# Last batch: which groups of tiles have their middle inside the attention, and which among the first up products

## Chip, cores and metric

The kernel runs on one core of a Trainium2 chip. The metric is the device time of one launch in microseconds, taken as the median of several runs. The kernel before was timed three times: 832.84 us median, 830.18 to 834.52. One further execution was recorded by the profiler.

## What is computed

The reference turns four batches of 544 tokens with 64 channels through a tokenizer, a first attention with a relative bias, and a second block. The second block is what matters here:

```
h = rmsnorm(x, ln1_w)
y = causal attention of 4 heads (head size 16, 2 key heads) of h
x = x + y @ wo.T
flat = rmsnorm(x, ln2_w)
probs = softmax(flat @ router_w.T)           # 8 experts, the best 2 kept and rescaled
out = sum over e of weights[:, e] * ((silu(flat @ w1[e].T) * (flat @ w3[e].T)) @ w2[e].T)
result = x + out
```

Below, the *middle* is all that lies between the attention's output and the experts' input: the product with `wo`, the residual, the second norm, and the router.

## The kernel before

A batch has 544 tokens, that is eight tiles of 128 tokens and one of 32 (tile 8). The eight experts' hidden rows (8 times 170) lie one after the other as eleven blocks of 128 rows (NC is 11, the last block has 80).

**Order.** There is no scheduler at run time. ORDER is one list of steps written out by hand (lines 156 to 261). Each engine walks through this list and issues its own part of every step, so the list is the queue order of TensorE (PE), ScalarE (ACT), VectorE (DVE), GpSimd (POOL) and SyncE (SP) alike. An engine that waits in one step holds back all its later steps. `place(main, (steps, places))` (line 146) puts side steps ahead of the main steps with the given numbers; `after(i, ...)` (line 254) counts from the step behind O2 of tile i.

**Second attention of the last batch.** A2 takes the tiles from 8 down to 0, in a pipeline of three tiles: S2 of tile i (scores for the maxima, DVE reduces them, L1443), E2 of tile i+1 (scores again, transposed; ACT takes the exponentials, L1088) and V2 of tile i+2 (product with the values, L894), then X2 (L902) turns the output back and O2 (L1488, L1490) divides it on DVE. Tile i needs the keys of tiles 0 to i, so the steps get shorter towards tile 0.

**Middle of the last batch.** It is done in three groups of three tiles. `group(2)` is tiles 6 to 8, `group(1)` tiles 3 to 5, `group(0)` tiles 0 to 2. Its seven steps are:

- aosplit2: ACT casts the attention output to bf16 (L1018), DVE subtracts for the low part (L1313)
- turn4: PE transposes (L693), ACT copies (L1024)
- wo: PE products (L708, L709), DVE adds the residual (L1506; tile 8 has its own, L1509)
- rmsa: ACT squares (L1034), DVE takes the mean (L1307, L1308, L1558), POOL multiplies by the gain (L1265), takes the power -1/2 (L1161) and adds up the base (L1271)
- rmsb: DVE multiplies (L1563), ACT casts (L1018), DVE subtracts (L1313)
- turn5: PE transposes (L693), ACT copies into ht_m (L1024)
- router: PE products (L912), DVE copies, takes the maximum and subtracts (L1571 to L1579), ACT takes the exponential (L1113)

**Experts.** MOE is 33 steps up(t, c): three chunks t of tokens, eleven blocks c. In the last batch chunk 0 is tiles 6 to 8 (288 columns), chunk 1 tiles 3 to 5, chunk 2 tiles 0 to 2 (384 columns each). An up step is four matmuls (L931, L932), a Silu on ACT (L1121) and a product on DVE (L1628) that frees the pair of banks. In chunk 0 there are three pairs, from the first up of chunk 1 on two. The first up of chunk 1 uses the banks of the last up of chunk 0. With chunk 1 and 2 the down products of the chunk before (L949) go along; DVE works out the gates of all tiles in the first four steps of chunk 1 (lines 1590 to 1608, called at 1632), so all three routers must be done by then.

Exp and Silu need different tables on ACT, and a table load stands in ACT's queue directly before the activation that needs it.

Before the change, group 2 stands in the attention behind O2 of tile 6, group 1 behind O2 of tile 3 (the attention's tail), and group 0 among the up steps of chunk 0.

Of the kernel before, what the change touches and what calls it, by code (L numbers as in the profile page):

```python
# [26 lines left out]
B, C, TIME, V = 4, 64, 128, 64  # L27
# [118 lines left out]
def place(main, *sides):  # L146

    at = [(n, -1, n, e) for n, e in enumerate(main)]
    for c, (steps, places) in enumerate(sides):
        assert len(steps) == len(places)  # L150
        at += [(n - 0.5, c, k, e) for k, (e, n) in enumerate(zip(steps, places))]
    return [e for *_, e in sorted(at, key=lambda a: a[:3])]
# [12 lines left out]
MOE = [[("up", t, c)] for t in range(3) for c in range(NC)]  # L165
MOE_END = [[("down", m) for m in range(a, a + 3)] for a in range(0, 3 * NC, 3)]
# [9 lines left out]
def attention_order(one, two, late=0):  # L176

    def tile1(k):  # L180
        return k - late if one and 0 <= k - late < NT else None

    def tile2(k):
        return A2_TILES[k] if two and 0 <= k < NT else None

    def step(kind, i, *part):
        return [(kind, i, *part)] if i is not None else []

    def parts(kind, i, groups, *head):
        return [(kind, i, *head, n) for n in range(len(groups(i)))] if i is not None else []  # L190

    out = []
    for k in range(NT + 2 + late):
        i0, i1, i2, j0, j1, j2 = tile2(k), tile2(k - 1), tile2(k - 2), tile1(k), tile1(k - 1), tile1(k - 2)
        scores = sum((parts("S2", i0, a2_s, h) for h in range(heads(i0 or 0))), []) + parts("S1", j0, a1_s)
        e2 = [parts("E2", i1, a2_k, h) if h < heads(i1 or 0) else [] for h in range(NH)]
        t2 = step("T2", i1) if i1 is not None and heads(i1) == NH else []
        v2, v1, e1 = parts("V2", i2, a2_k), parts("V1", j2, a1_k), parts("E1", j1, a1_k)
        if i1 is not None:
            rest = (v2 + t2 + step("X2", i2) + step("T1", j1) + spread(e2[0] + e2[1] + e2[2], v1)  # L200
                    + step("O1", j2) + step("O2", i2) + spread(e2[3], e1))
        else:
            rest = v1 + step("T1", j1) + step("O1", j2) + v2 + step("X2", i2) + step("O2", i2) + e1
        out += spread(rest, scores) if scores and rest else rest + scores
    return [[s] for s in out]
# [3 lines left out]
A1, A2, A12 = (attention_order(*k) for k in ((True, False), (False, True), (True, True, A1_LATE)))  # L209
# [21 lines left out]
def of_pass(b, steps):  # L231


    return [[(e[0], 0 if e[0] in SETUP else b + SHIFT.get(e[0], 0)) + e[1:] for e in s] for s in steps]


ORDER = of_pass(-2, [[("fold", 0)], [("w2blocks", 0)], [("rel", 0)]] + TOK_X + place(TOK_HEAD + TOK_TAIL, (BIAS, BIAS_AT)))
# [11 lines left out]
def group(t):  # L249

    return [[(e[0], 2 + t)] for s in Y_MID for e in s[:1]]


def after(i, *later):

    n = A2.index([("O2", i)]) + 1
    return [n + k for k in later]


ORDER += of_pass(B - 1, place(A2, (group(2), after(6, 2, 5, 8, 11, 19, 22, 25)), (group(1), after(3, 2, 4, 7, 9, 17, 19, 21)))  # L260
                 + place(MOE + MOE_END, (group(0), [1, 2, 3, 4, 7, 8, 9])))


MIDDLE = {e[0] for s in Y_MID for e in s}
# [1459 lines left out]
```

## Time and profile before

| what | value |
|---|---|
| median of 3 runs | 832.84 us |
| profiled execution, its own time | 836.48 us |
| its span | 834.7 us |
| busy over the span: PE, DVE, ACT, POOL | 669.3 us (80%), 505.9 us (61%), 343.5 us (41%), 134.5 us (16%) |
| last batch, second attention, from the first exponentials of tile 8 | about 711 us to 770 us |
| last batch, chunk 0 of the up products | 770.22 us to 784.5 us |
| last batch, the rest | 784.5 us to 834.7 us |

PE is the busiest engine, but its matmuls overlap one another in the profile, so its share says less than the waits ahead of its instructions do. An idle time in brackets in the rows below is that of the engine named, and the name behind the arrow is the instruction that ended it.

Times within the profile are microseconds from the start of its span. The profiled execution has 1.78 us around its span and is 3.64 us above the median of the runs, within one run's scatter of it. Differences are worked out within the profile and then put on the median.

### The profile page before, as it was taken

How to read it: one execution, taken by the hardware profiler on the slowest of the kernel's cores; microseconds unless marked ns; L12 is line 12 of the kernel's file. 1: busy time of each engine (PE TensorE's matmuls, PEld its weight loads, DVE VectorE, ACT ScalarE, POOL GpSimd, SP SyncE). 2: the span in 40 equal slices, each digit the busy share in tenths (PEclk: the TensorE clock that was granted, in tenths of full speed). 3: DMA queues.
4: the chain of work that ended last, by engine and by line, in shares of the span. 5: the costliest groups of instructions: out<-in, count | busy, mean ns of one | idle time of the engine just before them, and what ended most of it. 6: DMA issues, size and time to landing. Idle time of an engine off the chain costs nothing.

```text
span 834.7 us, 17460 instructions
## 1 busy us (share of the span) xinstructions
PE 669.3 (80%) x6924; PEld 496.2 (59%) x6941; DVE 505.9 (61%) x1247; ACT 343.5 (41%) x785; POOL 134.5 (16%) x249
## 2 busy tenths in 40 slices
PE   2559984577999788888999787888998689886787
PEld 2237863355776557655776556755786478554566
DVE  1533446655534588876534598776544888754566
ACT  0142333365533435455532435455543343455521
POOL 5300025000102133000102133000112130011000
PEclk9857996589998879999998899999999899987899
DMA  7560005000000500000000000000000000000000
GB/s 144 127 109 1 2 1 103 1 2 3 2 1 18 87 2 1 11 5 3 2 2 1 1 2 1 11 6 2 2 2 2 0 1 11 6 2 2 1 1 13
DMA packets 23932, 14.36 MB, mean 17 GB/s; under 512 B 14510, under 2 KB 23726, under 8 KB 23854
## 3 DMA queue, kind: packets, MB, share of 16 engines
q1 hardware_dynamic: 23246, 12.72, 8.1%
q8 instruction: 56, 0.92, 0.4%
q10 hardware_dynamic: 608, 0.55, 0.2%
q14 instruction: 22, 0.18, 0.1%
HBM read 12.18 MB, written 1.09 MB: 16 GB/s over the span
## 4 chain that ended last, share of the span: by engine, by line
PE 54%; DVE 22%; ACT 14%; issue 6%; POOL 2%; DMA 2%; SPq 1%; ACTq 0%; DVEq 0%; POOLq 0%
PE bank L805 8%; PE bank L949 7%; ACT pt L1088 6%; PE bank L894 5%; DVE hid L1628 4%; PE bank L875 3%; PE bank L673 3%; PE bank L787 3%; PE bank L834 3%; PE bank L931 3%; PE bank L932 2%; PE bank L793 2%; PE bank L788 2%; DVE gsum L1618 2%; PE bank L764 2%
## 5 line engine op out<-in xcount | busy, mean ns | idle before, releaser
L1443 DVE TENSOR_REDUCE pmax<-bank 128x1 f32<-128x512 f32 (+14 forms) x252 | 133.8, 541 | 102.0 <-PE bank L837 56.2
L1088 ACT ACTIVATE pt<-bank 128x512 f32<-128x512 f32 (+5 forms) x308 | 137.4, 484 | 113.9 <-PE bank L793 33.7
L931 PE MATMUL bank<-ht_m,wt_hi 128*128 128x384 bf16 (+3 forms) x264 | 89.7, 346 | 35.2 <-DVE hid L1628 34.4
L949 PE MATMUL bank<-w2s,hid 128*128 128x128 f32 (+4 forms) x792 | 108.8, 281 | 0.6 <-DVE hid L1628 0.6
L949 PEld LDWEIGHTS bank<-w2s,hid 128*128 128x128 f32 (+2 forms) x792 | 102.7, 191 | 8.3 <-issue 3.1
L1121 ACT ACTIVATE silu<-bank 128x384 f32<-128x384 f32 (+2 forms) x132 | 59.4, 464 | 103.8 <-PE bank L932 103.5
L805 PE MATMUL bank<-v,pt 128*128 128x65 f32 (+3 forms) x648 | 88.8, 280 | 5.7 <-ACT pt L1088 5.7
L1628 DVE TENSOR_TENSOR hid<-bank,silu 128x384 f32<-128x384 f32 (+2 forms) x132 | 66.0, 519 | 38.8 <-ACT silu L1121 38.2
L932 PE MATMUL bank<-ht_m,wt_lo 128*128 128x384 bf16 (+3 forms) x264 | 88.9, 343 | 0.0
L805 PEld LDWEIGHTS bank<-v,pt 128*128 128x128 f32 (+3 forms) x648 | 78.9, 187 | 15.4 <-issue 5.0
L875 PE MATMUL bank<-fqm,fk 128*128 128x128 bf16 x576 | 62.9, 224 | 16.7 <-ACT pt L1088 14.9
L1452 DVE CUSTOM_DVE_ANT_0 bank<-bank,relq 128x384 f32<-128x384 f32 (+6 forms) x60 | 33.4, 556 | 63.6 <-PE bank L764 63.5
L787 PE MATMUL bank<-qt,kt 128*128 128x128 bf16 (+1 forms) x324 | 63.6, 227 | 5.6 <-ACT pt L1088 4.1
L834 PE MATMUL bank<-fk,fq 128*128 128x384 bf16 (+5 forms) x183 | 62.0, 343 | 5.6 <-DVE pmax L1443 5.6
L931 PEld LDWEIGHTS bank<-ht_m,wt_hi 128*128 128x128 bf16 (+1 forms) x264 | 29.1, 110 | 59.2 <-DVE hid L1628 46.8
L788 PE MATMUL bank<-qm,kt 128*128 128x128 bf16 (+1 forms) x324 | 63.3, 226 | 0.0
L875 PEld LDWEIGHTS bank<-fqm,fk 128*128 128x128 bf16 x576 | 39.5, 100 | 39.5 <-issue 27.4
L894 PE MATMUL bank<-pt,vf 128*32 128x128 f32 (+2 forms) x1440 | 47.2, 263 | 11.9 <-ACT pt L1088 10.2
L1200 POOL TENSOR_SCALAR fqb<-rmax 128x4 bf16<-128x4 f32 x32 | 7.9, 246 | 272.5 <-DVE rmax L1482 272.5
L787 PEld LDWEIGHTS bank<-qt,kt 128*128 128x128 bf16 x324 | 33.2, 103 | 22.3 <-issue 11.5
L894 PEld LDWEIGHTS bank<-pt,vf 128*32 128x32 f32 (+1 forms) x1440 | 33.3, 110 | 20.2 <-issue 13.6
L793 PE MATMUL bank<-flipb,rel_hi 128*128 128x128 bf16 (+1 forms) x180 | 38.3, 225 | 0.0
(245 smaller groups left out, 1251.0 us busy)
## 6 DMA issues: line engine op xcount, KB each, us to landing
xs<-in_x SPq DMA_DIRECT2D x8, 1024.0 KB, 10.8
hid<-in_w SPq DMA_DIRECT2D x4, 320.0 KB
pt<-bias_ext SPq DMA_DIRECT2D x1, 576.0 KB, 4.0
out_dram<-res SPq DMA_DIRECT2D x3, 192.0 KB, 2.3
hid<-in_w SPq DMA_DIRECT2D x1, 340.0 KB, 6.5
hid<-in_tok_w SPq DMA_DIRECT2D x4, 72.0 KB
const<-in_const ACTq DMA_DIRECT2D x1, 212.5 KB, 3.1
pt<-in_const ACTq DMA_DIRECT2D x1, 192.0 KB, 4.4
```

Source lines behind the costliest of these rows:

```text
L787: nc.tensor.matmul(o, kt1[:, P * j:P * j + kw], qt[:, q0:q0 + w], start=True, stop=False)
L788: last = nc.tensor.matmul(o, kt2[:, P * j:P * j + kw], qm[:, q0:q0 + w], start=False, stop=(j > i))
L805: last = nc.tensor.matmul(bank[5][0:w, 0:C + 1], pt[0:kw, g % PT_RING, w * jj:w * jj + w], v1[0:kw, j, :], start=(j == 0), stop=(j == NT - 1))
L834: last = nc.tensor.matmul(dst[0:w, 0:k1 - k0], fq[:, h // 2, q0:q0 + w], fk[:, h % 2, k0:k1], start=True, stop=not diag)
L875: last = nc.tensor.matmul(o, fk[:, h % 2, P * j:P * j + kw], fqm[:, h // 2, q0:q0 + w], start=True, stop=(j < i))
L894: last = nc.tensor.matmul(bank[4][32 * h:32 * h + 32, 0:w], vf[0:kw, j, h % 2, :], pt[0:kw, g % PT_RING, q:q + w], start=(j == 0), stop=(j ...
L931: nc.tensor.matmul(dst, wt(wt_hi, first + c, r), ht_m[:, a:z], start=True, stop=False)
L932: last = nc.tensor.matmul(dst, wt(wt_lo, first + c, r), ht_m[:, a:z], start=False, stop=True)
L949: last = nc.tensor.matmul(dst[0:w, C * e0:C * (e0 + ne)], hid[0:r, t % 2, c, q0:q0 + w], w2s[0:r, C * blk:C * (blk + ne)], start=(c == 0), ...
L1088: nc.scalar.activation(pt[0:kw, g % PT_RING, 0:m * w], bank[plan.exp_bank[g]][0:kw, 0:m * w], ACT.Exp, scale=scale_).then_inc(s_exp, 1)
L1443: nc.vector.tensor_reduce(parts[:, n:n + 1], bank[g % 2][0:w, 0:cols[1] - cols[0]], AX.X, ALU.max).then_inc(s_red, 1)
L1628: nc.vector.tensor_tensor(hid[0:r, t % 2, c, 0:z - a], bank[2 * pair(n) + 1][0:r, 0:z - a], silu[0:r, n % 3, 0:z - a], ALU.mult).then_inc( ...
```

## The change

The three groups move one place on. Group 2 now has its steps in the tail of the attention, behind O2 of tile 3, where group 1 was, most of them one step earlier. Group 1 has its steps among the up products of chunk 0, ahead of those of group 0: its cast and transposes stand ahead of the very first up step. The last steps of group 0 move one up step back. Nothing else is changed, and no instruction is added or removed.

```
-ORDER += of_pass(B - 1, place(A2, (group(2), after(6, 2, 5, 8, 11, 19, 22, 25)), (group(1), after(3, 2, 4, 7, 9, 17, 19, 21)))
-                 + place(MOE + MOE_END, (group(0), [1, 2, 3, 4, 7, 8, 9])))
+ORDER += of_pass(B - 1, place(A2, (group(2), after(3, 1, 4, 7, 9, 16, 18, 20)))
+                 + place(MOE + MOE_END, (group(1), [0, 0, 1, 1, 4, 5, 10]), (group(0), [1, 2, 3, 4, 8, 9, 10])))
```

The order that results around the first up steps (the number after a middle step is the group):

```
before: O2 of tile 0, up 0, aosplit2 0, up 1, turn4 0, up 2, wo 0, up 3, rmsa 0, up 4, up 5, up 6,
        rmsb 0, up 7, turn5 0, up 8, router 0, up 9, up 10
after:  O2 of tile 0, aosplit2 1, turn4 1, up 0, wo 1, rmsa 1, aosplit2 0, up 1, turn4 0, up 2, wo 0,
        up 3, rmsb 1, rmsa 0, up 4, turn5 1, up 5, up 6, up 7, rmsb 0, up 8, turn5 0, up 9,
        router 1, router 0, up 10
```

## Rows read from the trace of the kernel before

**Rows 1.** Timeline, X2 of tiles 7 to 2, then 0: start, duration, engine, line, what.

```profile
727.06 0.33 PE L902 MATMUL bank<-const,ot 128*128 128x128 f32 x1
...
733.93 0.33 PE L902 MATMUL bank<-const,ot 128*128 128x128 f32 x1
...
740.64 0.33 PE L902 MATMUL bank<-const,ot 128*128 128x128 f32 x1
...
749.80 0.42 PE L902 MATMUL bank<-const,ot 128*128 128x128 f32 x1
...
755.50 0.33 PE L902 MATMUL bank<-const,ot 128*128 128x128 f32 x1
...
759.49 0.33 PE L902 MATMUL bank<-const,ot 128*128 128x128 f32 x1
...
769.95 0.48 PE L902 MATMUL bank<-const,ot 128*128 128x128 f32 x1 [0.38 <-ACT ot L1109]
```

**Rows 2.** Timeline, group 2's norm inside the attention; in brackets idle time and releaser.

```profile
744.68 0.35 DVE L1563 TENSOR_TENSOR qkv_y<-qkv_y,stat_y 128x192 f32<-128x192 f32 x1
...
745.06 0.35 ACT L1018 CAST hl_y<-qkv_y 128x192 bf16<-128x192 f32 x1 [1.27 <-DVE qkv_y L1563]
...
746.05 1.27 PE L894 MATMUL bank<-pt,vf 128*32 128x128 f32 x32 [2.01 <-ACT pt L1088]
```

**Rows 3.** Windows: stretch, length, busy PE, PEld, DVE, ACT, POOL, granted clock, DMA.

```profile
748.00:752.00 4.00, 4.00 (x38) 2.93 (x37) 1.87 (x7) 2.21 (x6) 0.00 (x0) 0.50 0.00 0
...
776.00:780.00 4.00, 2.01 (x16) 0.97 (x15) 2.94 (x9) 1.92 (x7) 1.44 (x2) 1.00 0.01 2
```

**Rows 4.** Windows, chunk 0 of the last batch, same columns.

```profile
770.00:784.50 14.50, 8.98 (x63) 5.42 (x63) 7.72 (x24) 9.98 (x20) 2.03 (x3) 0.85 0.00 1
```

**Rows 5.** Timeline, first up steps and group 0's first steps.

```profile
769.91 1.28 ACT L1121 ACT_TABLE_LOAD   x1
...
770.22 0.45 PE L931 MATMUL bank<-ht_m,wt_hi 128*128 128x288 bf16 x1
770.46 0.45 PE L932 MATMUL bank<-ht_m,wt_lo 128*128 128x288 bf16 x1
...
770.68 0.23 DVE L1490 TENSOR_TENSOR qkv_y<-bank,rec 128x64 f32<-128x64 f32 x1
...
771.42 0.41 ACT L1121 ACTIVATE silu<-bank 128x288 f32<-128x288 f32 x1 [0.23 <-PE bank L932]
771.73 0.34 ACT L1018 CAST hl_y<-qkv_y 128x192 bf16<-128x192 f32 x1
771.87 0.46 DVE L1628 TENSOR_TENSOR hid<-bank,silu 128x288 f32<-128x288 f32 x1 [0.96 <-ACT silu L1121]
...
772.24 0.35 DVE L1313 TENSOR_TENSOR hl_y<-qkv_y,hl_y 128x192 bf16<-128x192 f32 x1
...
772.65 0.50 PE L693 MATMUL bank<-identb,hl_y 128*128 128x128 bf16 x3 [0.30 <-DVE hl_y L1313]
...
773.18 0.48 ACT L1024 COPY ht_y<-bank 128x384 bf16<-128x384 bf16 x1 [0.39 <-PE bank L693]
...
775.35 0.36 ACT L1034 ACTIVATE sq<-x 128x192 f32<-128x192 f32 x1
...
775.74 0.35 DVE L1307 TENSOR_REDUCE stat_y<-sq 128x3 f32<-128x192 f32 x1
...
776.13 0.17 DVE L1308 TENSOR_SCALAR stat_y<-stat_y 128x3 f32<-128x3 f32 x1
```

**Rows 6.** Timeline, end of chunk 0: the router's exponential and its table loads.

```profile
779.94 0.41 ACT L1121 ACTIVATE silu<-bank 128x288 f32<-128x288 f32 x1
...
780.37 1.28 ACT L1113 ACT_TABLE_LOAD   x1
...
781.90 1.28 ACT L1121 ACT_TABLE_LOAD   x1
...
784.51 0.50 PE L931 MATMUL bank<-ht_m,wt_hi 128*128 128x384 bf16 x1 [3.23 <-DVE hid L1628]
```

## The prediction

> **What bounds the kernel now.** I read the page first and then, since the edit touches only the last batch's second attention and its first chunk of up products, three views of that stretch: where X2 of each tile starts, what the engines wait for in between, and the granted clock in windows. The attention is a chain PE to ACT to PE: the exponentials of a tile must be done before its product with the values starts. Seen from X2 to X2 [rows 1] its steps take 6.87, 6.71, 9.16, 5.70 and 3.99 us, with 7, 6, 5, 4 and 3 tiles of keys. The work falls steadily with the keys, so the third of these is out of line: it holds group 2's norm. The reader is to see there [rows 2] that ACT sits idle for 1.27 us, since group 2's cast stands in its queue ahead of two exponentials and waits for DVE's product (L1563), and that PE in turn sits idle for 2.01 us ahead of the values' product. Behind that stall the granted clock is 0.50, that is 1.2 of 2.4 GHz, from 748 to 752 us [rows 3].
>
> Chunk 0 of the up products is another matter. In its 14.5 us PE is busy for 8.98, DVE for 7.72 and ACT for 9.98 [rows 4], of which 3.84 are three table loads of 1.28 [rows 5, 6]. No engine is full; what bounds it is the order in which each queue waits for the others. The last wait of the chunk is PE's 3.23 us [rows 6]: the exponential of the router costs two table loads in a row ahead of the last two Silus, and the first up of chunk 1 needs the last product of chunk 0.
>
> **Part 1, group 2 leaves the middle of the attention (gain).** Two clean steps, 6.87 us at 7 tiles and 3.99 us at 3 [rows 1], give 0.72 us for a tile of keys. On that line the steps at 6, 5 and 4 tiles would take 6.15, 5.43 and 4.71 us. They took 6.71, 9.16 and 5.70: 0.56, 3.73 and 0.99 us too much. I take the sum, **-5.3 us**. The last part of it is the low clock alone, since that step holds no middle work. The lower end is the first step and PE's stall alone, 0.56 + 2.01 = 2.6 us, if the slow clock comes anyway. The upper end is 6.5 us, if the curve bends under the line between its ends by 0.4 us a step. I take the line, as the clock was full ahead of the stall and is full again later [rows 3].
>
> **Part 2, the tail gets group 2 for group 1.** The same kinds of instructions, less wide by a quarter (288 columns for 384), in nearly the same places. X2 of tile 2 to X2 of tile 0 takes 10.46 us now [rows 1]. The cast moves ahead of the last exponential of tile 2 and can hold it back by its 0.35 us; the narrower copies give back some 0.15. Everything else of the tail stays late for the same reasons. I take **+0.2 us**, between -0.4 and +0.8.
>
> **Part 3, group 1 goes into chunk 0 (cost).** It adds no DMA and moves nothing past a DMA: SP's next step is in the down products. POOL's three instructions a group stand alone on POOL there. What counts are the queues of ACT, DVE and PE. I walk through the new order with durations of [rows 5]:
>
> - *First Silu.* Transposes of group 1 now stand ahead of the first up step. They need DVE's subtraction, which stands behind O2 of tile 0 (done at 770.91): 770.9 + 0.35 subtraction + 0.5 transposes + 0.5 copy on ACT = 772.35. The load of the Silu table used to start at 769.91 and lay under PE's first products. A load stands directly before its activation, so it now stands behind that copy: 772.35 + 1.28 = 773.65, where the first Silu started at 771.42. **2.2 us late.**
> - *Second to fourth Silu.* Behind the first: Silu 0.41, product on DVE 0.46, residual 0.35, square 0.36, cast of group 0 0.34. The second Silu starts at about 775.7. On DVE the mean of group 1 (0.35 and two of 0.17) stands before group 0's subtraction, which ends near 776.5; PE's transposes wait for that, and the third up behind them. PE will be at the low clock by then, as it was at the start of the chunk (0.24 us from one 288-column product to the next [rows 5], so 0.96 for an up step). The third Silu starts near 778.0, the fourth near 779.3.
> - *Fifth Silu.* It stands behind the cast of group 1's norm and the square of group 0, and these behind DVE's residual, fourth product and norm product: near 781.3.
> - *Sixth to ninth.* DVE's mean of group 0, the transposes of group 1 and their copy come first, then three steps, then the norm of group 0: the ninth starts near 786.4 at the low clock and 784.7 at the full one, where it was 779.94 [rows 6].
> - *End.* The tenth Silu now comes ahead of the table loads, which saves 0.4, but two routers stand one behind the other on DVE (four small steps each), 0.5 to 0.7 us more than one. The number of loads stays at two, as the two exponentials are neighbours. The first up of chunk 1 starts at 792.6 at the low clock throughout and at 790.0 at the full one, against 784.51 [rows 6]: +8.1 or +5.5 us.
>
> The ends are thus: at least the 2.2 us of the first Silu, if all that follows fitted into the 4.5 us in which ACT is idle (14.5 - 9.98 [rows 4]) and which the group's 2.2 us of ACT work would not fill; at most 8.1 us. PE had the full clock from 776 to 780 us [rows 3], after some 4 us with hardly a pause; in the new order it pauses for over 2 us behind the second up. I expect it to recover for part of the chunk and take the middle of 5.5 and 8.1, **+6.8 us**. From there on nothing changes: the gates stand where they did, and chunk 1 and 2 have their columns ready.
>
> **On the table load.** A load takes 1.28 us [rows 6]; between the end of the first one there (781.65) and the start of the second (781.90) lie 0.25 us, in which the exponential itself runs. The Trainium skill, page ScalarE: Activation LUTs, section What ACT_TABLE_LOAD costs, has about 2.66 us for every switch, a drain of 1.38 included. By that the exposed load would make part 3 dearer by 1.4 us and the total +3.1 instead of +1.7. The trace does not agree: no drain of that length fits between the two rows, and the row's 1.28 us is used.
>
> **Sum.** -5.3 + 0.2 + 6.8 = +1.7 us. The profiled execution has 834.7 us of span and 1.78 around it, 836.48 us, and would come to 838.2. The median of the runs is 3.64 us below that execution, so I put the difference on the median: 832.84 + 1.7 = **834.5 us**. About 0.5% (4.2 us) is what a measurement of this kernel can tell from no change, so the forecast is no change.
>
> **Rivals.**
>
> *Faster: the chunk's pauses take the group in.* For it: ACT and DVE are idle for 4.5 and 6.8 us of the chunk [rows 4], and PE ends it with 3.23 us of waiting [rows 6]. Against it: those pauses are waits of in-order queues, and a second group lengthens each of them. Price: the first Silu's 2.2 us, of which the later steps catch up 1.0, so +1.2; with the attention at -6.0 the total is -6.0 + 0.2 + 1.2 = -4.6, 828.2 us. It decides if the ninth Silu starts less than 2 us later than now, counted from X2 of tile 0.
>
> *Slower: PE stays at 1.2 GHz through chunk 0 and into chunk 1.* For it: after 2 us of pause the clock was low at 748 us although PE was busy all of those 4 us [rows 3], and the new order has several such pauses. Against it: the clock came back within chunk 0 before. Price: the upper end of part 3, +8.1, and two further steps of chunk 1 at half clock. There the four 384-column products take 1.28 us at the low clock (0.32 each by the ratio of columns to the 0.24 of [rows 5]) and 0.64 at the full one, and six down products about as much again: 1.3 us a step, 2.6 for two. Total -5.3 + 0.2 + 8.1 + 2.6 = +5.6, 838.4 us. It decides if the windows show 0.50 at the end of chunk 0. The Trainium skill, page TensorE: Matmul & The Clock Gate, section What's actually happening, says "the default state is throttled, and activity releases the throttle"; by that rule an order that thins out PE's work is paid twice. The rows bear the direction out, not the size.
>
> *Slower: the attention does not get what is expected.* If the long step was the low clock's and not the queue's doing, or another wait takes the stall's place (the exponentials then wait for PE), part 1 gives its lower end, 2.6: -2.6 + 0.2 + 6.8 = +4.4, 837.2 us. ACT's 1.27 us behind L1563 speak against it.
>
> **Chances.** Forecast (no change within 0.5%) 0.48; pauses take the group in 0.17; low clock into chunk 1 0.25; attention gains little 0.10. So faster 0.17, same 0.48, slower 0.35. The range runs from 829.0 to 840.0: below, it leaves out the end of the first rival where everything falls well; above, it takes in both slower cases and some 1.5 us of scatter of the median. The forecast's own range is 831 to 837.
>
> **What would show it.** X2 of tile 5 to X2 of tile 4 at 5.4 us in place of 9.16, with no wait of ACT for L1563 and clock 1.00; the step behind it at 4.7. In chunk 0 the load of the Silu table behind the copy into ht_y, the first Silu 3.7 us behind the start of X2 of tile 0 (now 1.47), the ninth 15 to 16.5 us behind it (now 9.99), the first up of chunk 1 20.0 to 22.6 (now 14.56). The prediction is wrong if the attention gains under 4 or over 6.5 us, if chunk 0 grows by under 5 us, or if something behind chunk 0 changes.

## The result

The changed kernel takes 837.45 us (median of 19 runs, 834.59 to 839.39) against 833.05 us before (19 runs, 827.38 to 836.03). The ratio is 1.0057, with a 95% interval of 1.0041 to 1.0073: by this ratio the change costs 4.7 us, between 3.4 and 6.1 (the two medians as they stand are 4.40 us apart). The forecast was +1.7 us, 834.5 us, and "no change within 0.5%". The measured time lies within the stated range of 829 to 840 us, but the measured change, 0.57%, lies just beyond the 0.5%, and the whole interval lies on the slower side, from 0.41 to 0.73%. (A correction to the description ahead of the prediction: a batch has 1056 tokens, eight tiles of 128 and one of 32, not 544.)

The profiled execution took 836.27 us, with a span of 834.4 us. The part of the program that was not changed, from the start to X2 of tile 8, took 716.3 us in it and 719.7 us in the one before. In eleven further profiles, of kernels that all share this part, it lay between 714.5 and 718.8 us, so it scatters by itself. So I compare from X2 of tile 8 on: 118.13 us against 115.03, **+3.10 us**.

The timeline of the changed kernel, X2 of tiles 6 to 0 (start, duration, engine, line), answers to [rows 1]:

```profile
730.53 0.33 PE L902 MATMUL bank<-const,ot 128*128 128x128 f32 x1
...
736.45 0.33 PE L902 MATMUL bank<-const,ot 128*128 128x128 f32 x1
...
742.67 0.33 PE L902 MATMUL bank<-const,ot 128*128 128x128 f32 x1
...
747.18 0.33 PE L902 MATMUL bank<-const,ot 128*128 128x128 f32 x1
...
751.54 0.28 PE L902 MATMUL bank<-const,ot 128*128 128x128 f32 x1
...
756.92 0.42 PE L902 MATMUL bank<-const,ot 128*128 128x128 f32 x1
...
762.04 0.48 PE L902 MATMUL bank<-const,ot 128*128 128x128 f32 x1 [0.38 <-ACT ot L1109]
```

The steps from X2 to X2 are 5.92, 6.22, 4.51, 4.36, 5.38 and 5.12 us. The first three had 6.71, 9.16 and 5.70: the attention gained 4.92 us. The last three together take 14.86 for 14.45 us: the tail lost 0.41.

Then chunk 0, answering to [rows 5]. The reader is to follow how the load of the Silu table, which used to start ahead of PE's first up product, now waits behind the copy of the transposes:

```profile
762.77 0.23 DVE L1490 TENSOR_TENSOR qkv_y<-bank,rec 128x64 f32<-128x64 f32 x1
762.91 0.35 DVE L1313 TENSOR_TENSOR hl_y<-qkv_y,hl_y 128x192 bf16<-128x192 f32 x1
763.32 0.50 PE L693 MATMUL bank<-identb,hl_y 128*128 128x128 bf16 x3 [0.80 <-DVE hl_y L1313]
763.61 0.45 PE L931 MATMUL bank<-ht_m,wt_hi 128*128 128x288 bf16 x1
763.85 0.45 PE L932 MATMUL bank<-ht_m,wt_lo 128*128 128x288 bf16 x1
763.86 0.48 ACT L1024 COPY ht_y<-bank 128x384 bf16<-128x384 bf16 x1 [1.62 <-PE bank L693]
...
764.35 1.28 ACT L1121 ACT_TABLE_LOAD   x1
...
765.65 0.41 ACT L1121 ACTIVATE silu<-bank 128x288 f32<-128x288 f32 x1
766.09 0.46 DVE L1628 TENSOR_TENSOR hid<-bank,silu 128x288 f32<-128x288 f32 x1 [2.83 <-ACT silu L1121]
766.46 0.35 DVE L1506 TENSOR_TENSOR x<-bank,xl 128x192 f32<-128x192 f32 x1
```

The end of the chunk, answering to [rows 6]: both exponentials lie between one pair of loads, and PE waits 3.78 us for the last product:

```profile
779.81 1.28 ACT L1113 ACT_TABLE_LOAD   x1
...
781.10 0.22 ACT L1113 ACTIVATE gate_e<-gate_l 128x24 f32<-128x24 f32 x1
...
781.62 0.22 ACT L1113 ACTIVATE gate_e<-gate_l 128x24 f32<-128x24 f32 x1 [0.30 <-DVE gate_l L1579]
781.86 1.28 ACT L1121 ACT_TABLE_LOAD   x1
783.16 0.41 ACT L1121 ACTIVATE silu<-bank 80x288 f32<-80x288 f32 x1
783.60 0.45 DVE L1628 TENSOR_TENSOR hid<-bank,silu 80x288 f32<-80x288 f32 x1 [2.01 <-ACT silu L1121]
784.11 0.50 PE L931 MATMUL bank<-ht_m,wt_hi 128*128 128x384 bf16 x1 [3.78 <-DVE hid L1628]
```

Chunk 0, from X2 of tile 0 to the first up of chunk 1, takes 22.07 us where it took 14.56: +7.51. What follows takes 50.29 us for 50.19. The sum is -4.92 + 0.41 + 7.51 + 0.10 = +3.10 us.

The windows of the changed kernel (stretch, length, busy PE, PEld, DVE, ACT, POOL, granted clock, DMA) show what the chunk ran at. In the first two, 6 to 14 us behind X2 of tile 0, the clock is 0.50, the 1.2 GHz level, where before it was 1.00 from 6 to 10 us behind it [rows 3]. Over the whole chunk its mean is 0.58, where it was 0.85 [rows 4]:

```profile
768.00:772.00 4.00, 3.68 (x21) 2.23 (x21) 1.81 (x7) 1.30 (x3) 2.07 (x3) 0.50 0.00 0
772.00:776.00 4.00, 2.93 (x15) 1.92 (x15) 2.04 (x8) 2.21 (x6) 1.43 (x2) 0.50 0.00 0
776.00:780.00 4.00, 2.88 (x28) 1.87 (x27) 2.12 (x6) 2.15 (x6) 0.00 (x0) 0.84 0.01 2
```

### The profile page after: what moved, and what is told of

The parts are those of the page before. It is cut to its first block, busy times and chain, and to the rows that moved or that the text cites. A ratio compares the mean times of both kernels' runs of the same rounds, so it can differ in the third digit from the quotient of the medians.

```text
span 834.4 us, 17477 instructions
## 1 busy us (share of the span) xinstructions
PE 671.9 (81%) x6941; PEld 495.1 (59%) x6941; DVE 506.7 (61%) x1247; ACT 342.9 (41%) x785; POOL 134.2 (16%) x249
## 4 chain that ended last, share of the span: by engine, by line
PE 53%; DVE 22%; ACT 13%; issue 6%; DMA 2%; POOL 2%; SPq 1%; ACTq 0%; DVEq 0%; POOLq 0%
PE bank L805 8%; PE bank L949 7%; ACT pt L1088 6%; PE bank L894 5%; DVE hid L1628 4%; PE bank L875 3%; PE bank L931 3%; PE bank L787 3%; PE bank L834 3%; PE bank L932 3%; PE bank L673 2%; PE bank L793 2%; PE bank L788 2%; DVE gsum L1618 2%; PE bank L763 2%
## 5 line engine op out<-in xcount | busy, mean ns | idle before, releaser
L931 PE MATMUL bank<-ht_m,wt_hi 128*128 128x384 bf16 (+3 forms) x264 | 93.3, 358 | 34.1 <-DVE hid L1628 33.3
L932 PE MATMUL bank<-ht_m,wt_lo 128*128 128x384 bf16 (+3 forms) x264 | 92.4, 355 | 0.0
L875 PE MATMUL bank<-fqm,fk 128*128 128x128 bf16 x576 | 61.9, 222 | 16.9 <-ACT pt L1088 14.8
L834 PE MATMUL bank<-fk,fq 128*128 128x512 bf16 (+5 forms) x192 | 64.9, 342 | 6.2 <-DVE pmax L1443 6.2
```

What stands on the lines that cost most here:

```text
L834: last = nc.tensor.matmul(dst[0:w, 0:k1 - k0], fq[:, h // 2, q0:q0 + w], fk[:, h % 2, k0:k1], start=True, stop=not diag)
L875: last = nc.tensor.matmul(o, fk[:, h % 2, P * j:P * j + kw], fqm[:, h // 2, q0:q0 + w], start=True, stop=(j < i))
L931: nc.tensor.matmul(dst, wt(wt_hi, first + c, r), ht_m[:, a:z], start=True, stop=False)
L932: last = nc.tensor.matmul(dst, wt(wt_lo, first + c, r), ht_m[:, a:z], start=False, stop=True)
```

## The experiments

All ratios are to the kernel before, run beside it on the same chip. Kernels 6 and 7 have a single execution each (836.80 and 830.64 us), and so no ratio. "Stretch" is X2 of tile 8 to the end of the span, "chunk 0" is X2 of tile 0 to the first up of chunk 1, "middle" is the three steps from X2 of tile 6 to X2 of tile 3, "tail" the three from there to X2 of tile 0; all from one profile each.

| kernel | middle | tail | chunk 0 | rest | stretch | ratio, 95% interval |
|---|---|---|---|---|---|---|
| before | 21.57 | 14.45 | 14.56 | 50.19 | 115.03 | |
| before again (5) | 21.57 | 14.45 | 14.55 | 50.14 | 114.97 | 0.9988 (0.9962 to 1.0013) |
| changed | 16.65 | 14.86 | 22.07 | 50.29 | 118.13 | 1.0057 (1.0041 to 1.0073) |
| changed again (9) | 16.65 | 14.88 | 22.06 | 50.18 | 118.03 | 1.0052 (1.0033 to 1.0072) |
| 1: group 1 behind up 0 | 16.65 | 14.79 | 21.95 | 50.42 | 118.07 | 1.0055 (1.0040 to 1.0070) |
| 2: chunk's part alone | 21.76 | 10.05 | 21.75 | 50.22 | 118.04 | 1.0041 (1.0024 to 1.0057) |
| 3: attention's part alone | 16.65 | 19.01 | 14.58 | 50.25 | 114.75 | 1.0010 (0.9995 to 1.0026) |
| 4: norm later | 17.74 | 14.45 | 14.70 | 50.20 | 111.35 | 0.9975 (0.9959 to 0.9992) |
| 6: PE kept busy | 16.65 | 14.79 | 19.50 | 50.82 | 116.02 | |
| 10: the same, timed | 16.65 | 14.79 | 19.51 | 49.98 | 115.19 | 1.0015 (0.9998 to 1.0033) |
| 7: no Exp table | 16.65 | 14.90 | 18.08 | 50.25 | 114.14 | |
| 8: group 1 split | 17.73 | 10.61 | 16.41 | 49.03 | 108.04 | 0.9934 (0.9907 to 0.9961) |
| 11: the same, routers later | 17.74 | 10.60 | 16.56 | 49.04 | 108.20 | 0.9919 (0.9897 to 0.9941) |

The same steps in the same order repeat within 0.2 us from profile to profile, and the chunk too unless the clock differs, so one profile tells the parts apart although whole executions scatter by up to 9 us.

**1: is the exposed table load what the start costs?** In the changed kernel:

```
-(group(1), [0, 0, 1, 1, 4, 5, 10])
+(group(1), [1, 1, 1, 1, 4, 5, 10])
```

> The changed kernel, with group 1's first four steps behind the first up step instead of around it. My theory (the Silu table load is exposed behind the copy of group 1's transposes, and PE's first up waits for O2 of tile 0): the first Silu is again about 1.5 us behind the start of X2 of tile 0 (3.61 us in the changed kernel), and the first up of chunk 1 about 21 us behind it (22.07), so 1 to 2 us less in all. Rival (the chunk's later waits absorb the start): the first up of chunk 1 stays at 22.0 us behind X2 of tile 0 and the total is unchanged.

The first Silu came back to 1.47 us behind X2 of tile 0 (762.73), and nothing was won: the first up of chunk 1 came at 21.95 us for 22.07. The timeline of this kernel on ACT shows why:

```profile
762.69 1.28 ACT L1121 ACT_TABLE_LOAD   x1
...
764.20 0.41 ACT L1121 ACTIVATE silu<-bank 128x288 f32<-128x288 f32 x1 [0.23 <-PE bank L932]
...
765.96 0.48 ACT L1024 COPY ht_y<-bank 128x384 bf16<-128x384 bf16 x1 [1.11 <-PE bank L693]
...
767.43 0.36 ACT L1034 ACTIVATE sq<-x 128x192 f32<-128x192 f32 x1 [0.99 <-DVE x L1506]
...
768.00 0.41 ACT L1121 ACTIVATE silu<-bank 128x288 f32<-128x288 f32 x1
```

The second Silu starts 5.27 us behind X2 (5.32 in the changed kernel). In front of it in ACT's queue stand the copy, the square and the cast, and the square waits for group 1's transposes, product and residual, one behind the other. That chain sets the second Silu, wherever the first one is. My theory fell: in the changed kernel the load is exposed, but costs nothing of its own, as without it a chain of the same length sets the second Silu.

**2: the chunk's part alone.** In the changed kernel:

```
-place(A2, (group(2), after(3, 1, 4, 7, 9, 16, 18, 20)))
+place(A2, (group(2), after(6, 2, 5, 8, 11, 19, 22, 25)))
```

> Group 2 stays in the middle of the attention as before; groups 1 and 0 run in chunk 0 as in the changed kernel; the tail has no group. Theory: the cost of chunk 0 does not depend on the attention: 22 us from X2 of tile 0 to the first up of chunk 1; the middle step (X2 of tile 5 to X2 of tile 4) takes 9.2 us again; the tail (X2 of tile 2 to X2 of tile 0, 10.5 us) shrinks to about 8 us. Against the kernel before +7.5 - 2.5 = +5 us. Rival (chunk 0 is dear because the clock comes in low from the tail): with a tail without group 2 the clock is full at its start and the chunk takes 19 us or less.

The chunk takes 21.75 us although the clock comes in full. Windows of this kernel, ahead of X2 of tile 0 (764.33) and behind it:

```profile
756.00:764.00 8.00, 5.43 (x86) 3.37 (x83) 2.75 (x13) 4.30 (x15) 0.91 (x4) 1.00 0.00 1
766.00:778.00 12.00, 8.64 (x49) 5.21 (x47) 5.29 (x18) 6.43 (x15) 4.08 (x6) 0.50 0.00 0
```

The rival fell: the clock is lost within this order of the chunk, also where it came in full. Over the whole stretch the chunk's part alone costs 3.0 us, where +5 was expected. The tail without a group takes 6.07 us from X2 of tile 2 to X2 of tile 0, where it takes 10.46 with one: less than the 8 us expected. A group in the tail costs 4.4 us.

**3: the attention's part alone.** The kernel before, with group 2 moved as in the change and group 1 left in the tail:

```
-(group(2), after(6, 2, 5, 8, 11, 19, 22, 25)), (group(1), after(3, 2, 4, 7, 9, 17, 19, 21))
+(group(2), after(3, 1, 4, 7, 9, 16, 18, 20)), (group(1), after(3, 2, 4, 7, 9, 17, 19, 21))
```

> Groups 2 and 1 both in the attention's tail, chunk 0 as in the kernel before. Theory: the middle steps are as short as in the changed kernel (5.9, 6.2 and 4.5 us where before had 6.7, 9.2 and 5.7), chunk 0 is back at 14.6 us, and what is left is the second group's cost in the tail, 2 to 4 us on 10.5: in total -3 to 0 us against before. Rival (the tail cannot hide anything, as every engine there waits in a chain): tail +5 us or more, total above before.

The middle steps are exactly those of the changed kernel and the chunk is that of before. The second group costs 19.01 - 14.45 = 4.56 us in the tail, a little over the 2 to 4 us expected and under the rival's 5. The stretch is 0.3 us shorter than before, the ratio not to be told from 1. So the attention's gain of 4.9 us is real, and a second group in the tail takes nearly all of it back.

**4: is the long step the queue's doing?** In the kernel before, group 2's norm goes two places on, its second transposes three, its router four:

```
-group(2), after(6, 2, 5, 8, 11, 19, 22, 25)
+group(2), after(6, 2, 5, 8, 11, 21, 25, 29)
```

> The kernel before, with group 2's rmsb behind the last two exponentials of tile 4 in every queue (21 for 19), turn5 and router 3 and 4 steps later. Theory (the long step is the queue order: the cast waits for L1563 ahead of two exponentials): the step from X2 of tile 5 to X2 of tile 4 falls from 9.2 to 6.5 us or less, PE's 2.0 us of waiting and the clock of 0.50 behind it go, in total -2.5 to -4 us against before, and so faster than the changed kernel by 7. Rival (the group's work as such costs that time, wherever it stands in the middle): the step stays at 8 us or more, or the next one grows by what this one loses.

Group 2's cast now stands behind the last two exponentials of tile 4. Timeline of this kernel, the norm and PE's product with the values, answering to [rows 2]:

```profile
742.16 0.35 DVE L1563 TENSOR_TENSOR qkv_y<-qkv_y,stat_y 128x192 f32<-128x192 f32 x1
...
742.55 0.35 ACT L1018 CAST hl_y<-qkv_y 128x192 bf16<-128x192 f32 x1 [0.40 <-DVE qkv_y L1563]
```

```profile
742.12 1.08 PE L894 MATMUL bank<-pt,vf 128*32 128x128 f32 x32 [0.60 <-ACT pt L1088]
```

PE's wait falls from 2.01 to 0.60 us. The clock is 1.00 from 2.5 us ahead of X2 of tile 4 to 5.5 us behind it, where before it was 0.50 from 1.8 us ahead of that X2 to 2.2 us behind it [rows 3]:

```profile
738.12 0.33 PE L902 MATMUL bank<-const,ot 128*128 128x128 f32 x1
...
744.49 0.28 PE L902 MATMUL bank<-const,ot 128*128 128x128 f32 x1
```

```profile
742.00:746.00 4.00, 3.88 (x74) 2.99 (x75) 2.27 (x9) 2.21 (x7) 0.53 (x3) 1.00 0.00 0
746.00:750.00 4.00, 2.96 (x56) 2.15 (x54) 2.43 (x9) 2.06 (x6) 0.45 (x2) 1.00 0.02 4
```

The steps are 6.71, 6.37 and 4.66 us, the stretch is 3.7 us shorter than before, and the ratio says faster by 0.7 to 3.4 us. The same group in nearly the same place costs 17.74 - 16.65 = 1.1 us in this order and 4.9 us in the one before. The wait and the clock went together here, so their shares of the 3.8 us are not told apart.

**5: the kernel before again.** No edit.

> The kernel before once more under a new name. If the kernels differ only in the last batch's middle, its stretch from X2 of tile 8 to the end of the span is 115.0 us again and its ratio to itself 1.000. Rival (the changed kernels lose about 1.3 us outside that stretch, since the measured +4.4 us stands against +3.1 us in it): this kernel's start to X2 of tile 8 is shorter by 1 us or more than the 716.3 to 718.3 us of the five others, or its stretch is 114 us or less.

The stretch is 114.97 us, as expected, and the start takes 718.8 us, so the rival finds nothing. But the executions of this kernel run from 827.9 to 835.9 us, and its two profiled ones (836.48 and 835.58) lie 3.2 to 3.6 us above its medians, while those of the changed kernel (836.27 and 838.17) lie within 1.2 us of theirs. So the profiles, which say +3.1 us, may show before from its longer executions; that would account for the 4.7 us of the ratio. The other runs fit this: in 1, 3, 4, 8, 9 and 10 the ratio gives 1.1 to 1.6 us more than the stretch does, in both directions of change (experiment 4: -2.1 for -3.7), though in 2 it is 0.4 and in 11 0.1. The executions of before under 831 us had a mean granted clock of 0.91, those above 835 us mostly 0.90. Where in the kernel they save the time was not shown.

**6 and 10: what does PE's low clock cost?** In the changed kernel's `turn`, products that nobody reads are put into PE's waits, into the bank that the transposes then overwrite. Eight stand ahead of group 0's first transposes, four ahead of the second ones of each group:

```
+if b == B - 1 and at in (2, 3) and (name, at) != ("turn4", 3):
+    f, _ = job(name, b, at)
+    for _ in range(8 if name == "turn4" else 4):
+        nc.tensor.matmul(f[:, 0:TOK - 2 * CW], wt(wt_hi, W_ONE, P), ht_m[:, 2 * CW:TOK], start=True, stop=True)
```

> The changed kernel with products that nobody reads put into PE's waits in chunk 0 (8 ahead of group 0's first transposes, 4 ahead of each second ones, 288 columns each), so that PE pauses less. Theory (about a third of chunk 0's cost is the 1.2 GHz clock): the granted clock is full from about 3 to 4 us after the first up step and the first up of chunk 1 comes at 20 to 21 us behind X2 of tile 0 instead of 22.07. Rival (the chunk is bound by ACT's and DVE's order, PE's clock is beside it): 22 us or more, also with the full clock.

> Experiment 6 with times. It was 2.1 us shorter than the changed kernel from X2 of tile 8 to the end. If that is the clock's doing in every execution, its median is 1.5 to 2.5 us under that of experiment 9; rival (one execution's chance): the same within 1 us.

With 16 products more, the chunk is 2.6 us shorter: 19.50 and 19.51 us. What follows it took 50.82 us in one and 49.98 in the other, which I leave open. The windows of experiment 6 show the full clock from about 5 us behind X2 of tile 0 (764.38):

```profile
766.00:770.00 4.00, 4.00 (x24) 2.44 (x21) 1.11 (x4) 2.99 (x6) 0.59 (x1) 0.55 0.02 4
770.00:774.00 4.00, 2.68 (x26) 1.75 (x25) 2.38 (x8) 1.75 (x6) 2.08 (x3) 1.00 0.00 0
774.00:778.00 4.00, 2.96 (x23) 1.96 (x23) 3.08 (x10) 2.78 (x8) 1.43 (x2) 1.00 0.01 2
```

Timed, the median was 835.12 us where the changed kernel beside it (experiment 9) had 838.55: 3.4 us less, more than the 1.5 to 2.5 expected, and the two kernels' executions do not overlap (831.67 to 836.72 and 837.03 to 840.13). So the clock's part of the cost is not one execution's chance.

**7: what do the router's table loads cost?** Square in place of the exponential for groups 1 and 0 of the last batch; the softmax of the router is left out for them.

```
-nc.scalar.activation(gate_e[:, part(i), :], gate_l[:, part(i), :], ACT.Exp)
+nc.scalar.activation(gate_e[:, part(i), :], gate_l[:, part(i), :], ACT.Square if b == B - 1 and i < 4 else ACT.Exp)
```

> The changed kernel with Square in place of the exponential for the routers of groups 1 and 0, so that no Exp table is loaded in chunk 0; the softmax of the router is left out for these tiles. Theory (the first load lies beside DVE's two routers, the second is exposed): the first up of chunk 1 comes 1.3 us earlier, at 20.8 us behind X2 of tile 0. Rival (both loads are exposed): 19.5 us.

Neither theory had 18.08 us. The windows of this kernel (X2 of tile 0 is at 760.27) show why: here too the clock was full from some 5 us on, without any added products.

```profile
764.00:768.00 4.00, 1.66 (x18) 0.96 (x17) 2.19 (x8) 2.08 (x6) 2.07 (x3) 0.89 0.00 0
768.00:772.00 4.00, 2.46 (x22) 1.65 (x19) 2.98 (x10) 2.52 (x7) 1.57 (x3) 1.00 0.00 0
```

The experiment must thus be compared with number 6, whose Silus start at the same times up to the tenth (14.77 against 14.78 us behind X2): 19.50 - 18.08 = 1.4 us, about the one exposed load. The other lies beside DVE's two routers. These equal times also say that the 2.6 us of experiments 6 and 10 are the clock's, and not some other effect of the added products. The tenth Silu and the first up of chunk 1, in experiment 6 and in 7:

```profile
779.16 0.41 ACT L1125 ACTIVATE silu<-bank 128x288 f32<-128x288 f32 x1
...
783.88 0.50 PE L935 MATMUL bank<-ht_m,wt_hi 128*128 128x384 bf16 x1 [3.78 <-DVE hid L1632]
```

```profile
775.04 0.41 ACT L1121 ACTIVATE silu<-bank 128x288 f32<-128x288 f32 x1
...
778.35 0.37 PE L931 MATMUL bank<-ht_m,wt_hi 128*128 128x384 bf16 x1 [2.36 <-DVE hid L1628]
```

Up to the last steps of the chunk the order of instructions is the changed kernel's, and yet in this one profile the clock came back early, which it did in none of the four profiles of the changed kernel and of experiments 1 and 2. I can't say from these runs what decides it.

**8 and 11: a version that beats both.** Experiment 4, and group 1 split: its mean behind the scores of tile 0, so that POOL takes tile 0's maximum first, and its norm, second transposes and router among the up steps. This is 11, against the kernel before; in 8 the two routers stand at 9 for 10.

```
-place(A2, (group(2), after(6, 2, 5, 8, 11, 19, 22, 25)), (group(1), after(3, 2, 4, 7, 9, 17, 19, 21)))
- + place(MOE + MOE_END, (group(0), [1, 2, 3, 4, 7, 8, 9]))
+place(A2, (group(2), after(6, 2, 5, 8, 11, 21, 25, 29)), (group(1)[:4], after(3, 2, 4, 7, 13)))
+ + place(MOE + MOE_END, (group(1)[4:], [1, 3, 10]), (group(0), [1, 2, 3, 4, 7, 8, 10]))
```

> Experiment 4's order, and group 1 split: its mean behind the scores of tile 0 in the tail (so POOL takes tile 0's maximum first), its norm, second transposes and router among the up steps of chunk 0, router beside group 0's. Theory (in the tail each step of a group is paid, in the chunk as well, but the router's share of the tail goes and shares the chunk's table loads): tail 8 us instead of 10.5, chunk 0 16 us instead of 14.6, total 1 us below experiment 4. Rival (the chunk pays as much for half a group as the changed kernel for a whole one, 3.7 us): total 1 us or more above experiment 4.

> Experiment 8 with both routers one up step later, as the changed kernel has them: the tenth Silu then stands ahead of the table loads. Theory: the first up of chunk 1 comes 0.4 us (one Silu) earlier, 16.0 us behind X2 of tile 0, in total at or 0.5 us under experiment 8 (6 to 7 us under before). Rival (the two routers' steps on DVE end the chunk, and they start later): 16.8 us or more.

Both beat every other: 0.9934 and 0.9919, some 5.5 and 6.8 us under the kernel before and 10 to 11 us under the changed one. X2 of tile 0 and the first up of chunk 1 in experiment 8:

```profile
759.06 0.33 PE L902 MATMUL bank<-const,ot 128*128 128x128 f32 x1 [0.38 <-ACT ot L1109]
...
775.47 0.50 PE L931 MATMUL bank<-ht_m,wt_hi 128*128 128x384 bf16 x1 [3.67 <-DVE hid L1628]
```

Against experiment 4 the tail falls by 3.85 us (2.5 were expected), the chunk rises by 1.7 (1.4 expected), and the stretch is 3.3 us shorter, where 1 was expected. Between the two there is nothing: 16.41 and 16.56 us for the chunk, so the Silu that 11 puts ahead of the loads is lost again in DVE's routers, which start 0.5 us later behind X2. The expected 16.0 us was not reached, nor the rival's 16.8. What follows the chunk differs as well (49.03 us in 8 for 50.20 in 4), which neither theory had.

**9: the changed kernel again.** No edit.

> The changed kernel once more under a new name, beside the others of this call. If its low clock in chunk 0 belongs to the order and not to one execution, the first up of chunk 1 is again 22 us behind X2 of tile 0 and the stretch from X2 of tile 8 to the end 118.1 us; against before +3 to +5 us. Rival (it is by chance of one execution; without the Exp loads the same order had the full clock after 5 us): 19.5 us and 115.6 us.

Chunk 0 takes 22.06 us and the stretch 118.03: in two profiles of this order as it stands, and in those of experiments 1 and 2, the clock was low for most of the chunk. The rival's 19.5 us was not seen without added products or a change further on. Whether every timed execution was like that is not shown: the shortest of the changed kernel, 834.59 us, had a mean granted clock of 0.906, most of the others 0.893 to 0.898.

## Why the prediction came out as it did

**Part 1, the attention: right, 0.4 us too large.** Forecast -5.3, measured -4.92. The three steps were to take 6.15, 5.43 and 4.71 us and took 5.92, 6.22 and 4.51. The line through the clean steps missed the second by 0.8. Tile 4 still has eight exponentials where tile 3 has four, so the work falls in a jump and not along a line; that this is the whole 0.8 was not tested. The mechanism, a cast in ACT's queue ahead of exponentials and the low clock behind PE's wait, is shown by experiment 4, which moved the norm with the second transposes and the router behind it, and left all else. It doesn't part the two.

**Part 2, the tail: right.** Forecast +0.2, measured +0.41, of which 0.37 are in the step where the cast came ahead of the last exponential.

**Part 3, chunk 0: the sum right within its ends, three steps of it wrong.** Forecast +6.8 between 5.5 and 8.1, measured +7.51. The walk gave the ninth Silu at 14.8 us (full clock) to 16.5 us (low clock) behind X2; it started at 15.93. The first step that failed is "*First Silu* ... 2.2 us late", taken there as part of the cost and as the lower end: the Silu was 2.1 us late, but experiment 1 took that away and won 0.1 us. The second is the clock's share, "I expect it to recover for part of the chunk", for which the middle was taken: the clock stayed at 0.50 until about 777.3, some 15 us behind X2, and was full for only some 3.4 us of the 22. Experiments 6 and 10 price the clock at 2.6 us, as large as the distance between the two ends of the forecast. The third is "The tenth Silu now comes ahead of the table loads, which saves 0.4". The tenth starts 1.41 us behind the ninth, since the copy of group 0's second transposes now stands between them. From the ninth Silu to the first up of chunk 1 it takes 6.14 us, 6.13 with the clock full (experiment 6), and 4.57 before; the walk at the full clock had 5.3. The walk was too long, in turn, up to the ninth: 14.8 us at the full clock, where experiment 6 measured 13.37. So its 20.0 us for the full clock is near the measured 19.5 because a term 1.4 us too large and one 0.8 us too small offset each other; that is luck.

The page of the Trainium skill on the clock gate (TensorE: Matmul & The Clock Gate, What's actually happening) speaks of activity that releases the throttle. The runs here agree in the direction: with 16 added products the clock was full 5 us behind X2, and the chunk was 2.6 us shorter.

The drain of 1.38 us that the Trainium skill, page ScalarE: Activation LUTs, section What ACT_TABLE_LOAD costs, adds to a table load did not show in the changed kernel either: ACT's copy ends at 764.34, the load runs from 764.35 to 765.63, and the Silu starts at 765.65.

**The rivals.** That the chunk's pauses take the group in fell: the ninth Silu came 5.9 us later, not under 2. That the clock stays low into chunk 1 was right for most of chunk 0 and wrong as to its price in chunk 1: the rest took 50.29 us for 50.19. The clock was low at the start of chunk 1, but it had been so before as well (mean 0.56 from 784 to 788 us, and 0.53 from 784.5 to 788 before). That the attention gains little fell.

**The sum.** In the profiles +3.1 us for +1.7; by the ratio +4.7, between 3.4 and 6.1. Of the 1.4 us between forecast and profile 0.7 are chunk 0's, 0.4 the attention's, 0.2 the tail's and 0.1 what follows. The other 1.6 us are only in the timed executions, and stay open. That the forecast came so near to the profile is in part luck: -4.92 and +7.51 are each larger than what is left of them.

**What it came to.** A group's middle has a price by its place: 1.1 us in the middle of the attention in a good order and 4.9 in the one before, about 4.4 in the tail, 7.5 as a second group in chunk 0, of which 2.6 are the clock's. The change took a group out of the place that could be cheapest, and whose price of 4.9 was mostly the order's, and put one into the dearest.

## What to carry to other kernels

Where steps of one chain are strewn into the queues of another, look for the one instruction that stands ahead of ready work and waits; moving it two places here was worth 3.7 us of the stretch (experiment 4), and moving the whole group into the tail 0.3 (experiment 3). Before moving work out of a place, ask whether its price there is the work's or the order's. When an order thins out PE's work, price every step at both clocks: in chunk 0 here the two lay 2.6 us apart, and the low one held for most of it in four profiles of five without added products.

## What the runs showed of the hardware

The granted clock can go either way on nearly the same instructions: in the one profile of experiment 7 it was full from 5 us on in chunk 0, in the changed kernel only after 15 us. It can differ in later stretches too. In experiments 8 and 11 what follows chunk 0 took 49.0 us for 50.2; the pause of 2.1 us that DVE's first gated tile puts into PE in chunk 1 came as before, but the clock stayed full behind it in experiment 11, while it fell to 0.50 from 798 to 801 us in the kernel before. That this is the whole 1.2 us was not shown. Windows from 11 to 19 us behind the first up of chunk 1, first of experiment 11, then of the kernel before:

```profile
787.00:795.00 8.00, 6.04 (x42) 4.06 (x43) 6.13 (x12) 1.97 (x4) 0.00 (x0) 1.00 0.00 0
```

```profile
795.50:803.50 8.00, 6.35 (x34) 4.20 (x34) 5.06 (x10) 1.47 (x3) 0.00 (x0) 0.79 0.00 0
```
